# Relu and DMA additions for the first block's scores, and column tiles for the second block's z sums

### What does this kernel compute?

```python
def gat_layer(x, W, a_src, a_dst, bias, src, dst, heads, out_c, concat):
    n = x.shape[0]
    h = (x @ W).reshape(n, heads, out_c)
    al_s = jnp.einsum('nhc,hc->nh', h, a_src)
    al_d = jnp.einsum('nhc,hc->nh', h, a_dst)
    e = jax.nn.leaky_relu(al_s[src] + al_d[dst], NEG_SLOPE)      # slope 0.2
    m = jax.ops.segment_max(e, dst, num_segments=n)
    ex = jnp.exp(e - m[dst])
    z = jax.ops.segment_sum(ex, dst, num_segments=n)
    alpha = ex / (z[dst] + 1e-16)
    msg = h[src] * alpha[:, :, None]
    out = jax.ops.segment_sum(msg, dst, num_segments=n)
    out = out.reshape(n, heads * out_c) if concat else out.mean(axis=1)
    return out + bias

h = gat_layer(x, W1, a_src1, a_dst1, b1, src, dst, heads, out_c, concat=True)
h = jax.nn.elu(h)
out = gat_layer(h, W2, a_src2, a_dst2, b2, src, dst, heads=1, out_c=768, concat=False)
# x = layernorm(x + out), and the second block the same way on this x
```

### Which lines change?

In block 0 a score is written as `max(p0 + r, p1)`, p0 and p1 rows over destinations and r a number of the source. VectorE computed it in one pass for each of ten tiles. Now six of the ten tiles (three in the last head) are computed as `relu(0.8 * ad + r)`, with r = 0.8 of the source's score, by ScalarE into one of three slots, to which a DMA issued by GpSimd adds the row p1 in place. VectorE keeps the other four (seven). The destination scores get a row of their own in DRAM (`ad_rows`), broadcast once per head. To hold the slots, four buffers become one, and the broadcasts of rows go to 128 partitions instead of 125. The order in which heads are divided and stored moves too: z of the head before is evacuated and spread at the start of a head and not between its tiles.

In block 1 the z sums of 1250 destinations, in three pieces against 128 columns of ones, become four pieces of at most 375 against 32 columns of ones, each into its own 32 partitions of one PSUM bank.

```diff
--- before.py
+++ after.py
...
+    Z_PARTS = [(0, 375), (375, 375), (750, 250), (1000, 250)]
+    Z_COL = {c // P + i: 4 * i + j for j, (c, w) in enumerate(Z_PARTS) for i in range(w // P)}
...
+        r_slot = [pool_buf[:, at:at + N] for at in range(2 * F + N, 2 * F + 4 * N, N)]
         as_b = ring[:, 2, :]
...
+        SUMMED = [[0, 1, 2, 7, 8, 9]] * (HA - 1) + [[7, 8, 9]]
+        TAKEN = [[t for t in range(T) if t not in tiles] for tiles in SUMMED]
+        TAKEN_AT = [{0: (3,), 2: (4,), 4: (5,), 5: (6,)}] * (HA - 1) + [{0: (0, 1), 1: (2,), 2: (3,), 3: (4,), 4: (5,), 5: (6,)}]
...
 
+            for g in range(HA):
+                pool.wait_ge(*(spread_used_v, spreads(0, 6) // 2) if g == 0 else (pb_in, 16 * rows(g)))
+                for n in range(relus(g), relus(g + 1)):
+                    pool.wait_ge(relu_done, n + 1)
...
                 if g >= 1:
-                    sp.wait_ge(sub_done, T * g)
-                sp.dma_start(p_b[0:P], p_rows[g].partition_broadcast(P)).then_inc(pb_in, 16)
+                    sp.wait_ge(sub_done, subs(g))
+                    added(sp, min(g, HA))
+                sp.dma_start(p_b[:, :, :], p_rows[g].partition_broadcast(128)).then_inc(pb_in, 16)
...
+            sp.dma_start(ad_rows.rearrange("h (t p) -> (h t) p", p=P), row_out[0:HA * T, 1, :]).then_inc(ad_stored, 16)
             load_as(1)
+            load_ad(0)
+
+            def load_scores(g):
+                if g + 1 < HA:
+                    load_as(g + 1)
+                load_ad(g)
...
                 for t in range(T):
-                    if g >= 1:
+                    if g == HA - 1:
                         z_step(g - 1, t)
...
-            def turn_z(n, row):
-
-                pe.wait_ge(zi_done, 3 * (n + 1))
+            def turn_z(n):
+
+                pe.wait_ge(zi_done, z_rows_in(n + 1))
...
-                for t in range(T):
-                    last = nc.tensor.transpose(PS[0:P, 7, 2 * P + t:2 * P + t + 1], zb[row:row + 1, t * P:(t + 1) * P],
-                                               ident[row:row + 1, row:row + 1])
+                if n < HA:
+                    for t in range(T):
+                        last = nc.tensor.transpose(PS[0:P, 7, 2 * P + t:2 * P + t + 1], zb[CA:CA + 1, t * P:(t + 1) * P],
+                                                   ident[CA:CA + 1, CA:CA + 1])
+                else:
+                    for i in range(3):
+                        parts = len([w for _, w in Z_PARTS if w > i * P])
+                        last = nc.tensor.matmul(PS[0:P, 7, 2 * P + 4 * i:2 * P + 4 * i + parts],
+                                                zb[0:32 * parts, i * P:(i + 1) * P],
+                                                ident[0:32 * parts, 0:32 * parts:32], start=True, stop=True)
                 last.then_inc(zt_done, 1)
...
                 if c1 < 0:
                     pe.wait_ge(lo_done, HL[G1 + k] * T + t + 1)
-                    terms = [(ones[0:P, :], 0), (ones[0:P, :], 1)]
-                else:
-                    hs = [hh[0:P, k % 2, l, t, c1 * 128:(c1 + 1) * 128] for l in range(2)]
-                    terms = [(hs[0], 0), (hs[0], 1), (hs[1], 0)]
+                    for l in range(2):
+                        for j, (c, w) in enumerate(Z_PARTS):
+                            last = nc.tensor.matmul(PS[32 * j:32 * j + 32, bank, 0:w], ones[0:P, 0:32],
+                                                    ahl[0:P, l, t, c:c + w], start=t == 0 and l == 0,
+                                                    stop=t == T - 1 and l == 1)
+                    if t == T - 1:
+                        last.then_inc(z_done, 1)
+                    return
+                hs = [hh[0:P, k % 2, l, t, c1 * 128:(c1 + 1) * 128] for l in range(2)]
+                terms = [(hs[0], 0), (hs[0], 1), (hs[1], 0)]
...
+            def weights_of_head(g):
+
+                def relu(r):
+                    n = relus(g) + r
+                    t = SUMMED[g][r]
+                    if r == 0:
+                        act.wait_ge(ad_in, 16 * (g + 1))
+                    if r >= 3:
+                        act.wait_ge(mul_done, g * T + SUMMED[g][r - 3] + 1)
+                    elif g >= 1:
+                        act.wait_ge(mul_done, (g - 1) * T + SUMMED[g - 1][r + 3] + 1)
+                    nc.scalar.activation(r_slot[n % 3][0:P], ad_b[0:P], ACT.Relu, scale=1 - SLOPE,
+                                         bias=al_rest[0:P, g % 2, t:t + 1]).then_inc(relu_done, 1)
+
+                def exp(t):
+                    if t in SUMMED[g]:
+                        n = relus(g) + SUMMED[g].index(t)
+                        x_ = r_slot[n % 3][0:P]
+                        act.wait_ge(add_done[n % 3], 16 * (n // 3 + 1))
+                    else:
+                        n = TAKEN[g].index(t)
+                        x_ = ring[0:P, n % 2, :]
+                        act.wait_ge(sub_done, subs(g) + n + 1)
+                    nc.scalar.activation(x_, x_, ACT.Exp, bias=al_low[0:P, g % 2, t:t + 1]).then_inc(exp_done, 1)
+
+                for r in range(3):
+                    relu(r)
+                if g == HA - 1:
+                    for t in range(T):
+                        exp(t)
+                        last_steps(g, t)
+                    return
+                if g >= 1:
+                    act.wait_ge(a_used, T * g)
+                    sums_out(slice(CA, CA + 1), 3 * ((g - 1) % 2))
+                    z_out(g - 1, CA, range(3))
+                for t in range(3):
+                    exp(t)
+                m_out(g + 1)
+                exp(3)
+                relu(3)
+                relu(4)
+                exp(4)
+                relu(5)
+                if g >= 1:
+                    elu_exp(g - 1, CA, g - 1, 2)
+                    elu_relu(g - 1, CA, g - 1, 2)
+                for t in range(5, 8):
+                    exp(t)
+                if g >= 1:
+                    elu_high(g - 1, CA, 2)
+                exp(8)
+                exp(9)
+
...
                 act.wait_ge(z_done, k + 1)
-                sums_out(slice(0, 1), 3 * (5 * k % 2))
+                for parts, c, w in ((128, 0, 250), (64, 250, 125)):
+                    nc.scalar.activation(zb[0:parts, c:c + w], PS[0:parts, 3 * (5 * k % 2), c:c + w], ACT.Identity,
+                                         bias=eps_c[0:parts, 1:2]).then_inc(zi_done, 1)
...
+            def weights_of_head(g, beside=None):
+
+                def sub(t):
+                    n = TAKEN[g].index(t)
+                    if n == 0:
+                        if g == 0:
+                            dve.wait_ge(spread_used, spreads(g, 6))
+                            dve.wait_ge(spread_used_v, spreads(g, 6) // 2)
+                        else:
+                            dve.wait_ge(pb_in, 16 * rows(g))
+                    if n >= 2:
+                        dve.wait_ge(mul_done, g * T + TAKEN[g][n - 2] + 1)
+                    elif g >= 1:
+                        dve.wait_ge(mul_done, g * T)
+                    nc.vector.scalar_tensor_tensor(out=ring[0:P, n % 2, :], in0=p_b[0:P, 0, :],
+                                                   scalar=al_rest[0:P, g % 2, t:t + 1], in1=p_b[0:P, 1, :],
+                                                   op0=ALU.add, op1=ALU.max).then_inc(sub_done, 1)
+
+                def mul(t):
+                    dve.wait_ge(exp_done, g * T + t + 1)
+                    a_free(dve, g, t)
+                    if t in SUMMED[g]:
+                        e = r_slot[(relus(g) + SUMMED[g].index(t)) % 3][0:P]
+                    else:
+                        e = ring[0:P, TAKEN[g].index(t) % 2, :]
+                    nc.vector.scalar_tensor_tensor(out=a32[0:P, t, :], in0=e, scalar=1.0, in1=counts[0:P, t, :],
+                                                   op0=ALU.min, op1=ALU.mult).then_inc(mul_done, 1)
+
+                for t in range(T):
+                    for taken in TAKEN_AT[g].get(t, ()):
+                        sub(taken)
+                    mul(t)
+                    if beside:
+                        beside(t)
...
+            for g in range(HA - 1):
+                if g >= 2:
+                    dve.wait_ge(u_done, g - 1)
+                maxima(g + 1, lambda t: invert_z(g - 1) if t == 6 and g >= 1 else None)
+
+                def beside(t):
+                    if t == 2:
                         dve.wait_ge(zb_done, 3 * g)
                         elu_scale(g - 1, CA, 3 * ((g - 1) % 2), 2)
-                    if t == 10:
+                    if t == 5:
                         elu_sum(g - 1, CA, 2)
-
-                if g < HA:
-                    weights_of(g, activate if g >= 1 else None)
-                else:
-                    for t in range(T + 1):
-                        activate(t)
-            low_of_head(HA - 1)
+                    if t == 7:
+                        low_of_head(g - 1)
+
+                weights_of_head(g, beside if g >= 1 else None)
```

(129 more changed lines are left out.)

21 lines of the change are left out of this document (12 added, 9 removed).

### Where does the old version spend its time?

How to read it: one execution, slowest core, us unless ns; L and a number is a source line. 1 busy time by engine, 2 the same in 40 slices (tenths; PEclk the granted TensorE clock), 3 DMA queues, 4 the chain that set the end, 5 groups by cost and what they waited for, 6 DMA issues and landing times.

```text
span 1759.2 us, 21038 instructions
## 1 busy us (share of the span) xinstructions
PE 1442.5 (82%) x7669; PEld 991.4 (56%) x7669; DVE 1234.5 (70%) x1809; ACT 571.7 (33%) x731; POOL 85.3 (5%) x154
## 2 busy tenths in 40 slices
PE   6889855655567769959889989899998798999797
PEld 3566643323234437847767645555554356887686
DVE  7788868999999975888545736874965731114884
ACT  3245412244444441133113423533634531000410
POOL 6000000000000000000000100000000001000010
PEclk9999977777887788979899999899999899999799
DMA  3245210111111034412332323456335355110032
GB/s 102 53 120 192 93 34 15 43 54 54 44 50 53 13 99 123 127 36 68 126 115 81 93 90 75 98 125 106 83 56 108 69 57 205 62 62 21 1 110 75
DMA packets 96213, 140.30 MB, mean 80 GB/s; under 512 B 53759, under 2 KB 70967, under 8 KB 93663
## 3 DMA queue, kind: packets, MB, share of 16 engines
q1 hardware_dynamic: 85424, 80.72, 18.6%
q0 software_dynamic: 10704, 58.42, 10.9%
HBM read 100.65 MB, written 38.46 MB: 79 GB/s over the span
## 4 chain that ended last, share of the span: by engine, by line
PE 51%; DVE 28%; issue 7%; DMA 7%; ACT 5%; DVEq 1%; POOL 0%; ACTq 0%; SPq 0%; POOLq 0%
PE PS L719 14%; PE PS L908 9%; DVE ring L1489 7%; PE PS L722 7%; PE PS L987 5%; PE PS L818 5%; DVE ring L1540 4%; DMA h1s<-hl_out 4%; PE PS L760 4%; DVE areg L1555 3%; DVE ring L1555 3%; PE PS L791 2%; DVE areg L1562 1%; DVE hl_out L1598 1%; PE PS L842 1%
## 5 line engine op out<-in xcount | busy, mean ns | idle before, releaser
L987 PE MATMUL PS<-areg,hreg 125*128 125x375 f16 (+1 forms) x1440 | 267.1, 343 | 9.2 <-DVE wbuf L1583 7.5
L818 PE MATMUL PS<-areg,hreg 125*128 125x375 f32 (+1 forms) x480 | 206.0, 580 | 52.0 <-DVE areg L1555 51.9
L1153 ACT ACTIVATE ring<-ring,al_low 125x1250 f32<-125x1250 f32 x140 | 187.1, 1336 | 171.9 <-DVE ring L1540 169.8
L908 PE MATMUL PS<-hreg,areg 125*125 125x385 f16 (+1 forms) x1200 | 210.3, 336 | 13.9 <-ACT areg L1161 13.0
L1540 DVE SCALAR_TENSOR_TENSOR ring<-p_b,al_rest 125x1250 f32<-125x1250 f32 x140 | 210.9, 1514 | 7.5 <-DMA p_b<-p_rows 5.1
L987 PEld LDWEIGHTS PS<-areg,hreg 125*128 125x128 f16 x1440 | 141.4, 99 | 127.2 <-DVE wbuf L1583 8.2
L908 PEld LDWEIGHTS PS<-hreg,areg 125*125 125x125 f16 x1200 | 166.6, 140 | 56.1 <-issue 13.3
L818 PEld LDWEIGHTS PS<-areg,hreg 125*128 125x128 f32 x480 | 97.9, 213 | 141.0 <-issue 86.8
L1643 DVE CUSTOM_DVE_ANT_0 wbuf<-PS,wbuf 125x768 bf16<-125x768 f32 x40 | 36.7, 954 | 136.2 <-ACT hreg L1264 116.5
L760 PE MATMUL PS<-areg 128*125 x528 | 110.0, 352 | 17.4 <-issue 9.8
L719 PE MATMUL PS<-wbuf,xt 128*125 128x512 f16 x360 | 116.5, 394 | 7.1 <-DVE hreg L1718 5.6
(11 more groups left out here) (207 smaller groups left out, 2055.4 us busy)
## 6 DMA issues: line engine op xcount, KB each, us to landing
xt<-x1t POOLq DMA_DIRECT2D x38, 375.0 KB, 3.3
hreg<-in_L_gnn_W SPq DMA_DIRECT2D x48, 256.0 KB, 5.1
p_b<-p_rows SPq DMA_DIRECT2D x10, 1220.7 KB
h1s<-hl_out SPq DMA_DIRECT2D x28, 312.5 KB, 7.2
ring<-h1s POOLq DMA_DIRECT2D x10, 875.0 KB, 4.9
stage<-in_L_gnn_W SPq DMA_DIRECT2D x32, 192.0 KB, 4.9
w2b_s<-arow SPq DMA_DIRECT2D x32, 192.0 KB, 6.2
wbuf<-w1b_s POOLq DMA_DIRECT2D x3, 1536.0 KB, 6.8
```

The lines of the kernel that those rows point to most:

```text
L818: last = nc.tensor.matmul(PS[:, bank + q, 0:w], h0[0:P, t, g, :], a32[0:P, t, c:c + w], start=t == 0, stop=t == T - 1)
L908: last = nc.tensor.matmul(PS[0:P, b + i, 0:w], ahl[0:P, la, t, d * P:(d + 1) * P], hl2[0:P, lh, t, c:c + w], start=begin and la + lh == 0, ...
L987: last = nc.tensor.matmul(PS[:, bank + q, 0:w], lhs, ahl[0:P, l, t, c:c + w], start=t == 0 and i == 0, stop=t == T - 1 and i == len(terms) ...
L1153: nc.scalar.activation(ring[0:P, j % 2, :], ring[0:P, j % 2, :], ACT.Exp, bias=al_low[0:P, g % 2, t:t + 1]).then_inc(exp_done, 1)
```

### What were the times without the change?

| what | value |
|---|---|
| median of 3 runs | 1765.36 us |
| lowest and highest | 1762.77, 1772.41 us |
| the profiled execution, its time and its span | 1761.07 us, 1759.2 us |
| TensorE busy | 1442.5 us (82%) |
| VectorE busy | 1234.5 us (70%) |
| ScalarE busy | 571.7 us (33%) |
| GpSimd busy | 85.3 us (5%) |
| moved by DMA | 140.30 MB, mean 80 GB/s |

### Did it help?

Change in run time: -2.8%.

The kernel took 1715.59 us (median of 4 runs, 1713.25 to 1723.47) against 1765.09 us before: a ratio of 0.9721, with a 95% interval of 0.9678 to 0.9764. The profiled execution has a span of 1712.1 us, 47.1 us less than before.

The account below looks back on a forecast made before the run. The prediction took VectorE to bound the kernel in the first block, busy 48.25 of a head's 48.74 us. Its terms summed as 1765 - 43 (first block) - 7 (second block) = 1715 us, between 1685 and 1775.

Parts of the forecast that it names:

- both terms of its sum: 43 us gained in the first block (7 x 6.2) and 7 us in the second, taken from 1765 us.
- VectorE's saving: First block: 45 score passes x 1.514 = 68 us off VectorE, 9.1 us per period of 48.7, leaving 39.6.
- The cost of one addition: First block: a DMA addition of 625 KB, which also reads its target, estimated at 4 to 5 us.
- The sum for a head: First block, DMA work per head: 25 to 30 us of additions beside 10 to 12 of row loads.
- The period of a head: First block: DMA work and the addition chain both close to 40 us; period taken as 42.5 us, gaining 43 us.
- The strongest way to the other side: First block: additions of 8 us or more make a period near 60 us, kernel about 1835 us; slower by over 0.5%: 0.16.
- The z sums: Second block: four column tiles cut 1.07 us a step to about 0.35; 7 us in the first head, nothing later.

### Why was the prediction right?

It was right in the time, 1715 for 1715.59 us, and in where the gain would come from. But both terms of its sum missed, in opposite directions: 43 us forecast and 38.8 measured in the first block, 7 forecast and 11.2 measured in the second. That they cancel to half a microsecond is luck.

**VectorE's saving: right.** I forecast that six score passes fewer leave VectorE 39.6 us of work in a head of the first block, which took 48.7 us. It is busy for 39.17 us.

**The cost of one addition: right.** I estimated 4 to 5 us of all DMA engines for an addition of 625 KB. Its queue's packets took 22.3% of the span after, 10.9% before: 381.8 - 191.8 = 190 us for 45 additions, 4.2 us each. The sum for a head, 25 to 30 us of additions and 10 to 12 of row loads, had the right size too. The queues' shares of the engines in the head from 444.78 to 489.69 us:

```profile
q0 software_dynamic: 864, 3.75, 56.6%
q1 hardware_dynamic: 2414, 3.05, 27.5%
```

That is 25.4 us of additions and 12.4 us of row loads and stores, 37.8 us in all: less than VectorE's work, and so not what bounds the head by itself.

**The period of a head: the step that missed.** I wrote that the chain of last addition, row load, addition, weights, relu and addition was "close to 40" like VectorE's work, and took a period of 42.5 us. It had to be summed. It is 7.8 us from the start of the row load to the start of the last addition of the first round, 14.2 us of adding, 7.9 us of exponential, weights and relus, and 15.0 us of adding: 44.9 us. What I left out is that the additions come in two rounds of three, and that the chain pays each round in full: an addition that takes 4.2 us of all engines lands after 12.4 us, as those of its round share the engines with it. The last additions of the two rounds are 29.2 us of the chain, and the row load, ScalarE's work and the issues between them come on top with 15.7 us. The heads' end came 32.2 us earlier where I had 43.

The main cause of the measured outcome is this: VectorE lost 9.1 us of work per head, the chain of DMA additions and row load took its place as what sets the period, and it was just fast enough, 44.9 us against 48.6 to 51.5 before. That they set it was shown from both sides. With the additions turned into plain copies (the sum is then left out), which land in 7.6 us, the period was 39.67 us and the kernel took 1678.29 us; with the additions over 128 partitions instead of 125 (they land in 9.3 us) it was 39.68 us and 1685.08 us. And with the three row broadcasts back on 125 partitions, the row load in that chain took 12.0 instead of 6.4 us, the period was 50.9 us, and the kernel took 1767.82 us, no faster than before the change. So the line that looks like a detail, 128 for 125 in the row loads, decides whether the change pays at all: it is worth 52 us here, and 7.8 us in the kernel before (1757.79 us), where VectorE waited for this load in the last head alone.

Why a load to 125 partitions is slow is seen in the load itself: before, the DMA engines are 3 tenths busy while it runs, at 133 GB/s in its undisturbed slices, and 9 tenths busy with 128. The Trainium skill, "DMA: Bandwidth & Descriptors", section "Why a DMA increments its semaphore by 16 and not by 1", says that a transfer is given the largest number of engines up to 16 that divides the slowest dimension of both its sides. For 125 that is 5, 0.31 of the engines, and for 128 it is 16; the trace agrees. I had the 12.02 us of the load among my rows and the 128 in the diff, and I took the 12 us for the new loads too. Had that been right, the time would have been near 1768 us, no gain at all: that the load in the chain takes 6.4 us is luck as well.

For the additions, which GpSimd issues, the width matters in another way. The same section of the Trainium skill makes an exception on trn2 for some direct copies that GpSimd issues: they are given 16 engines also where 16 does not divide the number of partitions. The trace of the additions agrees with that exception. With a single addition over 125 partitions in flight, 32 packets started within 1.3 us, and they fill all 16 engines (116.6%, a packet counted whole where it starts), where the narrow load kept 3 tenths busy. What differs is the time of a packet of 5000 bytes: 0.76 us with 125 partitions, and 0.40 us with 128, where 54 packets started in as long. Over a whole head an addition then takes 4.2 us of the engines with 125 partitions and 3.5 us with 128 (53.0% of 39.68 us for six), and in 452.60 to 466.80 us of the changed kernel, with a round of them under way, the engines are 0.96 busy. Why the packets are slower with 125 partitions no run here shows.

**The strongest way to the other side: its condition did not hold.** I had named a slower kernel, 1835 us, in case an addition takes 8 us or more of the DMA engines; 4.2 was measured. The real way to lose the gain was the width of the loads.

**The z sums: mis-sized, and placed too narrowly.** I forecast that four column tiles would cut 1.07 us a step to 0.35 and gain 7 us in the first head, nothing in the others. A step (TensorE's matmuls for one of the ten tiles of sources) fell by 0.55 us, since eight matmuls on four tiles still cost about 0.53 us: half, and not a third. But the other heads gained too: with the z sums put back alone, the kernel took 1726.82 us, so they are worth 11.2 us, some 6 us of it in the first head and the rest in the last three. In one of the heads between, the period fell only by 0.5 us, close to the nothing forecast; in the last, TensorE has no features to compute, and its matmuls behind the last weights end sooner. How the other 5 to 6 us split into matmuls, transposes and evacuations was not taken apart.

The Trainium skill, "TensorE: Matmul & The Clock Gate", section "Part 3: Packing small matmuls — row/col tiling", has matmuls on different column tiles run side by side. The trace agrees in kind: 2500 columns pass in 0.53 us, and in 1.07 us before.

So 43 + 7 was forecast. By the medians it was 38.8 + 11.2. The spans of the profiled executions give 34.1 + 13.0, and by them 32 us of the first block's part lies in its heads and some 2 us behind them. In the trace before, a store of `x1t` of 11.08 us stood in the chain of the first block's second layer, which the trace after does not show, worth about 3 us; whether the change moved it was not tested.

### What carries over to other kernels?

When work moves from a busy engine to transfers, the sum of the engines' busy times is not enough: write out the loop that the buffers close (load, transfer, compute, transfer, load again), with each transfer's time from issue to landing, and compare it with the engine's period. Look at the partition count of every transfer in such a loop, and read the share of DMA engines that are busy while it runs alone, and the time of one packet; if the share is a third, or the packets are slow, a transfer over 128 partitions, with three idle rows more, may be faster. And a slow load that costs little under a busy engine can be what decides once that engine is relieved.

### What did the hardware show that was not expected?

- A broadcast of two rows of 5000 bytes to 125 partitions (1220.7 KB, as the page counts) took 12.0 us, to 128 partitions (1250.0 KB) 6.4 us. The first kept 3 tenths of the DMA engines busy, the second 9.
- An addition of 610 KB by DMA from SBUF to SBUF over 125 partitions, up to three in flight, landed in 12.4 us, over 128 partitions (625 KB) in 9.3 us, and a plain copy over 125 in 7.6 us.
- With one addition in flight all 16 DMA engines work, over 125 partitions as over 128, but a packet of 5000 bytes takes 0.76 us over 125 and 0.40 us over 128.
- GpSimd spent 0.84 us on issuing an addition over 125 partitions (5.05 us for six), and 0.52 us on a copy (3.13 us for six).
- Eight matmuls against 32 columns of ones, of 375 and 250 columns on four column tiles, cost 0.53 us where six against 128 columns cost 1.07 us: a factor of 2, with 3.3 times fewer columns on each tile.
